# A graph-convolution and mixture-of-experts kernel: routing by maximum, index and scan operations, result weights gathered with the rows, second bias added in the expert loop

## Chip, cores and metric

One Trainium2 chip, one core. The metric is the device time of one execution in microseconds (us), the median of several runs.

## What is computed

1,250 nodes with 512 features, 20,000 edges. Two layers, each with a residual:

```python
h = gcn_conv(layernorm(x), W1, b1); h = relu(h)      # symmetric-normalised scatter-add over the edges
x = x + gcn_conv(h, W2, b2)
n = layernorm(x)
logits = n @ router_w.T + router_b                   # 8 experts
topk_val, topk_idx = top_k(logits, 2)
weights = softmax(topk_val)
cw = sum_k weights[k] * onehot(topk_idx[k])          # (1250, 8)
y_e = (silu(h1) * h2) @ fc2_w[e].T + fc2_b[e]        # h1, h2: the halves of n @ fc1_w[e].T + fc1_b[e]
out = x + sum_e cw[:, e] * y_e
```

## The kernel before

The nodes are padded to 1,280 and held as NT = 10 tiles of 128 rows. `graph_block` holds everything up to the routing, `expert_block` the experts. Each is a block of five instruction streams (SP, GpSimd, TensorE, ScalarE, VectorE) that meet at a barrier between the blocks (line 103 in the rows). All order is written out by hand, with semaphores; within an engine instructions run in the order of the code.

**Graph block.** A count matrix of the edges is built by one-hot products (`hot`, L969 and L535; `hot` is made by VectorE with one scalar of each partition from an fp16 row of 640). Then come the first aggregation (`aggregate1`, L573), the product with W2 (L593) and the second aggregation (`aggregate2`, L598). For each tile m it runs 20 products (L608), then four transposes of normalised tile m-2 (L422, called at L614), then the router's products of tile m-3 (L619), all into PSUM bank 1. Behind them VectorE (L1026 to L1043) adds the aggregate to the residual `xres` (L1028), takes mean and variance (L825, L826), waits for ScalarE's square root (`root`, L673), refines its reciprocal in five small steps and writes the normalised tile (`xn1`, L1040). SP stores it to `rows_dram` (L343). ScalarE's order is root of tile m, then the copy of transposed tile m out of PSUM (L777 to L782). After tile 4 VectorE also splits fc2's bias into parts for fp32r products (`split_fc2b`, L1007). `link` (L794) makes VectorE wait for its own last instruction.

**Routing** (L1052 to L1130) starts once all logits are there. VectorE finds the two largest logits by reductions, comparisons and index arithmetic over [128, 10, 8], and the softmax weights (Exp on ScalarE, L784). TensorE counts the ranks of all tokens within their experts (L628, L630) and the experts' totals (L634). VectorE turns totals into starts of whole 128-row tiles by comparisons with thresholds and three doubling steps (L1089 to L1101), and each token's rank into a place (L1102 to L1112). For both choices it writes one-hot matrices in fp32: `at_place` (place within a tile) and `in_tile` (which tile), the latter also times the token's number and times its weight (L1115 to L1121). TensorE multiplies them (L663, 40 fp32 products) into a table with, for each tile, its 128 token numbers and 128 weights. VectorE turns that into `tok_i`, `tok_w` and `next_i` (L1125 to L1129), and GpSimd gathers the first tile's rows (L407). Beside this, combined weights are transposed (L647), copied (L787) and multiplied with fc2's bias (L655), VectorE adds that to `xres` (`add_biases`, L1045) and SP stores `xres` to `out` (L349).

**Expert block.** A loop over 8 experts, and for each a loop over its tiles of 128 gathered rows (at least two; 25 in all in this input). TensorE (`tile`, L1317): 48 products for fc1 (three fp32r products per fp32 one, upper and lower parts), transposes of `a` (`turn`), 24 products for fc2 into bank Y, and within these the transposes of the next gathered tile. VectorE: `gate` and `up` (bias adds and product), lower parts of `a` and `x`, and the indices and weights of the tile (L1421, L1470, L1471). ScalarE: `weigh_y` of the tile before (bank Y times the row's weight, L1373), Silu, upper parts. GpSimd: scatter-add of weighted rows to `out` in HBM (L1267), gather of the tile after next (L1274). Weights of the next expert are split by ScalarE (upper, L1382) and VectorE (lower, L1426): chunks 3 to 5 in an expert's first tile, chunks 0 to 2 of the next expert right after it, before its second tile. The very first expert's chunks are all split ahead of its first tile. SP loads weight chunks and biases.

## Time and profile before

| | |
|---|---|
| median of 3 runs | 792.48 us (791.78 to 793.84) |
| the profiled execution | 794.08 us |
| its span | 792.1 us |
| TensorE busy | 724.2 us (91%) |
| VectorE busy | 468.9 us (59%) |
| ScalarE busy | 266.8 us (34%) |
| GpSimd busy | 92.8 us (12%) |

The span runs from the first to the last instruction and DMA of the profiled execution. PE is TensorE's matmuls, PEld its weight loads, DVE VectorE, ACT ScalarE, POOL GpSimd, SP SyncE; a "q" behind a name is that engine's sequencer. PEclk is TensorE's granted clock as a share of 2.4 GHz. Busy shares are averages over stages with different limits.

### The profile page before, as it was taken

What the parts mean: (1) busy time and instruction counts of PE and PEld (TensorE: products, weight loads), DVE (VectorE), ACT (ScalarE), POOL (GpSimd) and SP (SyncE); (2) the same over time, 40 slices, a digit from 0 to 9 for tenths busy, and PEclk for the clock granted to TensorE, in tenths of its full rate; (3) what the DMA queues carried; (4) which work ended last, traced back from release to release, by engine and by line L of the source; (5) the groups of instructions that cost most, each with busy time, mean ns of one, the idle gap of its engine ahead of it and who ended that gap; (6) DMA issues with size and microseconds to landing.
All of it is one profiled execution on the core that took longest, in us unless ns stands there. A gap on an engine that the chain in (4) does not pass through costs nothing.

```text
span 792.1 us, 10804 instructions
## 1 busy us (share of the span) xinstructions
PE 724.2 (91%) x3595; PEld 554.3 (70%) x3595; DVE 468.9 (59%) x895; ACT 266.8 (34%) x389; POOL 92.8 (12%) x84
## 2 busy tenths in 40 slices
PE   3876999799999984879999999999999999999994
PEld 1533545488978873668888888888878888888883
DVE  6888779632336657686337547457586766355331
ACT  5573122132320111334225344244444553141111
POOL 3000000000000000112112202212121212102111
PEclk9998999999999995579999999999999999999997
DMA  6000010000008110651175193394857651152111
GB/s 231 1 1 0 0 54 1 3 1 0 1 22 328 53 41 11 212 221 28 26 252 174 41 323 102 72 358 129 304 163 263 237 187 31 36 185 41 26 26 27
DMA packets 20585, 83.45 MB, mean 105 GB/s; under 512 B 3074, under 2 KB 3330, under 8 KB 13376
## 3 DMA queue, kind: packets, MB, share of 16 engines
q1 hardware_dynamic: 14832, 69.53, 23.0%
q0 software_dynamic: 5712, 13.37, 8.6%
q8 instruction: 26, 0.43, 0.2%
q14 instruction: 15, 0.12, 0.0%
HBM read 70.69 MB, written 12.20 MB: 105 GB/s over the span
## 4 chain that ended last, share of the span: by engine, by line
PE 55%; DVE 2%; issue 0%; ACT 0%; POOL 0%; DVEq 0%; POOLq 0%; ACTq 0%
PE ps L1328 50%; PE ps L1308 5%; DVE wlo_a L1426 1%; POOL out L1267 0%; DVE a L1441 0%; ACT ysb L1373 0%; DVE xlo L1416 0%; ACT t L1388 0%; DVE t L1432 0%; ACT xhi L1377 0%; DVEq L1226 0%; DVEq L1225 0%; DVEq L1439 0%; DVEq L1431 0%; POOLq L1298 0%
## 5 line engine op out<-in xcount | busy, mean ns | idle before, releaser
L1328 PE MATMUL ps<-whi,xlo 128*128 128x512 f32 x384 | 108.9, 406 | 0.0
L1328 PE MATMUL ps<-whi,xhi 128*128 128x512 f32 x384 | 106.2, 399 | 0.7 <-ACT xhi L1377 0.7
L1390 ACT ACTIVATE ahi<-ps 128x512 fp32r<-128x512 f32 x48 | 28.7, 598 | 178.3 <-PE ps L1308 178.3
L1328 PEld LDWEIGHTS ps<-whi,xhi 128*128 128x128 f32 x384 | 72.7, 190 | 18.6 <-ACT xhi L1377 1.1
L1328 PEld LDWEIGHTS ps<-whi,xlo 128*128 128x128 f32 x384 | 71.6, 192 | 15.4
L1426 DVE TENSOR_TENSOR wlo_a<-raw,whi 128x2048 fp32r<-128x2048 f32 x33 | 74.4, 2286 | 9.3 <-ACT whi L1382 9.3
L969 DVE TENSOR_SCALAR hot<-iota,key 128x640 bf16<-128x640 f16 x208 | 66.8, 381 | 16.4 <-PE ps L535 12.0
L1328 PE MATMUL ps<-wlo_a,xhi 128*128 128x512 f32 x256 | 71.6, 402 | 0.0
L1432 DVE TENSOR_TENSOR t<-ps,bias 128x512 f32<-128x512 f32 x48 | 33.1, 690 | 63.9 <-PE ps L1328 63.8
L535 PE MATMUL ps<-hot,stat_s 128*128 128x320 bf16 x416 | 67.4, 310 | 3.3 <-issue 0.9
L1267 POOL DMA_INDIRECT out<-ysb,row_i x25 | 57.0, 2279 | 78.5 <-ACT ysb L1373 78.5
L1445 DVE TENSOR_TENSOR alo<-ps,ahi 128x512 fp32r<-128x512 f32 x48 | 33.1, 690 | 55.5 <-ACT ahi L1390 55.5
L1274 POOL DMA_INDIRECT xg<-expert_inputs,next_i x25 | 26.8, 1073 | 289.1 <-DVE next_i L1421 287.1
L1328 PE MATMUL ps<-whi,alo 128*128 128x512 f32 x192 | 58.5, 406 | 0.0
L1328 PEld LDWEIGHTS ps<-wlo_a,xhi 128*128 128x128 f32 x256 | 49.3, 192 | 12.0
L1382 ACT ACTIVATE whi<-raw 128x2048 fp32r<-128x2048 f32 x31 | 56.9, 1906 | 0.0
L535 PEld LDWEIGHTS ps<-hot,stat_s 128*128 x416 | 34.7, 100 | 30.7 <-issue 17.8
L1328 PE MATMUL ps<-whi,ahi 128*128 128x512 f32 x192 | 55.4, 411 | 0.0
L1437 DVE TENSOR_TENSOR a<-ps,bias 128x512 f32<-128x512 f32 x48 | 33.0, 688 | 33.6 <-PE ps L1328 33.6
L1388 ACT ACTIVATE t<-t 128x512 f32<-128x512 f32 x48 | 30.1, 628 | 54.0 <-DVE t L1432 54.0
L440 PE MATMUL ps<-Wg,xnT 128*128 128x512 f32 x80 | 41.2, 656 | 6.9 <-ACT xnT L689 4.2
L1328 PE MATMUL ps<-wlo_a,ahi 128*128 128x512 f32 x152 | 41.7, 396 | 0.0
(236 smaller groups left out, 1045.5 us busy)
## 6 DMA issues: line engine op xcount, KB each, us to landing
raw<-in_wall SPq DMA_DIRECT2D x33, 1024.0 KB, 6.0
raw_b<-in_wall SPq DMA_DIRECT2D x15, 1024.0 KB, 6.4
bias<-in_fc1b SPq DMA_DIRECT2D x8, 1024.0 KB, 8.4
xres<-in_x SPq DMA_DIRECT2D x3, 768.0 KB, 6.4
expert_inputs<-xn SPq DMA_DIRECT2D x9, 256.0 KB, 2.0
out<-xres SPq DMA_DIRECT2D x9, 256.0 KB
Wg<-in_W SPq DMA_DIRECT2D x2, 1024.0 KB, 8.0
xg<-expert_inputs,next_i POOLq DMA_INDIRECT x26, 3.4
```

The source lines that it names most:

```text
L440: return pe.matmul(bank(H_BANKS[t]), xnT[:, t % 2, k, :], Wg[:, k, :], start=(k == 0), stop=(k == KD - 1))
L535: mm = pe.matmul(o[:, 0:HOTW // 2], of_source, hot[:, j, half * HOTW // 2:(half + 1) * HOTW // 2], start=False, stop=False, skip_group_che ...
L969: v.tensor_scalar(hot[:, j, :], iota[:, :], key[:, j:ET][:, bass.ds(i, 1)], float(-HOTW * b), ALU.subtract, ALU.is_equal).then_inc(hot_mad ...
L1267: pool.indirect_dma_start(out, bass.IndirectOffsetOnAxis(row_i[:, :], 0), ysb[:, :], None, compute_op=ALU.add).then_inc(y_added, 16)
L1308: tr = pe.transpose(to[:, k * P:(k + 1) * P], of[:, k * P:(k + 1) * P], ident[:, :])
L1328: mm = pe.matmul(o, l[:, k, :], w(e, c)[:, k, :], start=start and n == 0, stop=stop and n == len(steps) - 1)
L1382: act.activation(chunk(upper(e, c)), loaded(e, c), ACT.Copy).then_inc(hi_act, 1)
L1388: act.activation(t1[:, q, :], t1[:, q, :], ACT.Silu).then_inc(sl_made, 1)
L1426: v.tensor_tensor(chunk(lower(e, c)), loaded(e, c), chunk(upper(e, c)), ALU.subtract)\
L1432: v.tensor_tensor(t1[:, q, :], bank(2 * q), bias[:, e % 2, q, 0, :], ALU.add)\
L1437: v.tensor_tensor(a[:, q, :], bank(2 * q + 1), bias[:, e % 2, q, 1, :], ALU.add)\
L1445: v.tensor_tensor(alo[:, q, :, :].rearrange("p k n -> p (k n)"), bank(4 + q), ahi[:, q, :, :].rearrange("p k n -> p (k n)"), ALU.subtract)\
```

## The change

The diff is cut to what is added and to short removals; what is taken out besides is named in the text and stands in the code above.

- **Routing.** The logits of a tile go to one of three PSUM banks in turn, and VectorE chooses per tile (`choose`): bias add, `max` (the eight largest, in order), `max_index`. For the first six tiles this stands in the aggregation's loop, for the last four behind it. Padding rows get an index that matches no expert. Both choices are compared and multiplied in one operation each. The totals' products come before the ranks'. Rounding up to whole tiles is a maximum with an add and two shifts, the starts are one scan.
- **Table.** `at_place` and `in_tile` are fp16, made by 40 operations on one tile each with scalars of each partition; the table holds only token numbers; TensorE's 20 products wait for one tile each.
- **Weights.** `cw` (8 weights a row) is stored behind each row of `rows_dram`, whose rows are now 520 wide, so it comes with the gather (which waits for it). `tok_w` is gone.
- **Second bias.** The product of combined weights with fc2's bias, its transposes, `split_fc2b` and `add_biases` go. Instead SP loads each expert's bias to all partitions, VectorE adds it to bank Y at the start of the following tile (`add_bias2`), and ScalarE scales the sum in SBUF.
- **Order.** `out` gets `xres` during the aggregation. ScalarE copies tile m-2 after the root of tile m. The Exp and Silu tables are loaded ahead.

```diff
-        iota_g = sb("iota_g", [P, GT], F32)
+        iota_g = sb("iota_g", [P, GT], FP16)
...
+        at_place = at("at_place", [P, TOP, NT, P], FP16, CT_AT)
+        in_tile = at("in_tile", [P, TOP, NT, GT], FP16, CT_AT + TOP * NT * P * 2)
...
                 sp.wait_ge(xn_made, NT + t + 1)
-                sp.dma_start(rows_dram[t * P:t * P + n, :], xn1[0:n, t % 4, :]).then_inc(rows_stored[t % 4], 16)
+                sp.dma_start(rows_dram[t * P:t * P + n, 0:D], xn1[0:n, t % 4, :]).then_inc(rows_stored[t % 4], 16)
+                sp.wait_ge(agg2_out, t + 1)
+                sp.dma_start(out[t * P:t * P + n, :], xres[0:n, t, :]).then_inc(out_stored, 16)
+            sp.wait_ge(cw_made, 1)
+            full = (NT - 1) * P
+            sp.dma_start(rows_dram[0:full, D:ROW].rearrange("(t p) e -> p t e", p=P), cw[:, 0:NT - 1, :])\
+              .then_inc(cw_stored, 16)
+            sp.dma_start(rows_dram[full:N, D:ROW], cw[0:TAIL, NT - 1, :]).then_inc(cw_stored, 16)
             all_rows_stored(sp)
-            for t in range(NT):
-                n = P if t < NT - 1 else TAIL
-                sp.wait_ge(agg2_out, NT + t + 1)
-                sp.dma_start(out[t * P:t * P + n, :], xres[0:n, t, :]).then_inc(out_stored, 16)
...
             all_rows_stored(pool)
             pool.wait_ge(zero_out, 32)
+            pool.wait_ge(cw_stored, 32)
             pool.wait_ge(next_set, 1)
...
+                        if s >= 3:
+                            pe.wait_ge(lg_read, s - 2)
                         for k in range(KD):
-                            mm = pe.matmul(bank(1)[:, s * EX:(s + 1) * EX], xnT[:, s % 2, k, :], rwT[:, k, :],
-                                           start=(k == 0 and s == 0), stop=(k == KD - 1), skip_group_check=True)
+                            mm = pe.matmul(bank(LG_BANKS[s % 3])[:, s * EX:(s + 1) * EX], xnT[:, s % 2, k, :],
+                                           rwT[:, k, :], start=(k == 0), stop=(k == KD - 1), skip_group_check=True)
                         mm.then_inc(lg_ps, 1)
...
             mem = mem_b[:, :, :].rearrange("p t e -> p (t e)")
+            for t in range(NT):
+                mm = pe.matmul(bank(5)[:, 0:EX], ones_b[:, :], mem_b[:, t, :], start=(t == 0),
+                               stop=(t == NT - 1))
+            mm.then_inc(sums_ps, 1)
             pe.matmul(bank(2)[:, 0:NT * EX], below[:, :], mem, start=True, stop=False, skip_group_check=True)
             for s in range(1, NT):
                 mm = pe.matmul(bank(2)[:, s * EX:NT * EX], ones_b[:, :], mem[:, 0:(NT - s) * EX],
                                start=False, stop=(s == NT - 1), skip_group_check=True)
-            for t in range(NT):
-                mm = pe.matmul(bank(5)[:, 0:EX], ones_b[:, :], mem_b[:, t, :], start=(t == 0),
-                               stop=(t == NT - 1))
             mm.then_inc(rank_ps, 1)
...
+            for n in range(TOP * NT):
+                k, t = n // NT, n % NT
+                pe.wait_ge(spots_made, n + 1)
+                mm = pe.matmul(bank(1)[:, 0:GT], at_place[:, k, t, :], in_tile[:, k, t, :],
+                               start=(n == 0), stop=(n == TOP * NT - 1))
             mm.then_inc(table_ps, 1)
...
-            for m in range(NT):
-                root(6 + m, sd[:, m:m + 1], mv[:, m, 1:2])
+            def copy_xn1T(m):
                 act.wait_ge(xnT_ps, NT + m + 1)
                 if m >= 2:
                     act.wait_ge(lg_ps, m - 1)
                 act.activation(xnT[:, m % 2, :, :].rearrange("p k n -> p (k n)"), bank(6 + m % 2),
                                ACT.Copy).then_inc(xnT_made, 1)
+            for m in range(NT):
+                if m == NT - 1:
+                    copy_xn1T(m - 2)
+                root(6 + m, sd[:, m:m + 1], mv[:, m, 1:2])
+                if 2 <= m < NT - 1:
+                    copy_xn1T(m - 2)
+            copy_xn1T(NT - 2)
+            copy_xn1T(NT - 1)
+            act.preload_act_table(ACT.Exp)
             act.wait_ge(var_made, 6 + NT)
-            act.activation(mx[:, 3, :], mx[:, 2, :], ACT.Exp).then_inc(root_made, 1)
-            for t in range(NT):
-                act.wait_ge(cwT_ps, t + 1)
-                act.activation(cwT[:, t, :], bank(6 + t % 2)[0:3 * EX, 0:P], ACT.Copy)\
-                   .then_inc(cwT_made, 1)
+            act.activation(mx[:, 1, :], mx[:, 0, :], ACT.Exp).then_inc(root_made, 1)
+            act.preload_act_table(ACT.Silu)
...
+            def choose(t):
+                cols = slice(t * EX, (t + 1) * EX)
+                v.wait_ge(lg_ps, t + 1)
+                v.tensor_tensor(lg[:, t, :], bank(LG_BANKS[t % 3])[:, cols], rb_bc[:, :], ALU.add).then_inc(lg_read, 1)
+                v.wait_ge(lg_read, t + 1)
+                link(v.max(best[:, t, :], lg[:, t, :]))
+                return v.max_index(which[:, t, :], best[:, t, :], lg[:, t, :])
+            v.wait_ge(pool_made, 25)
...
             for m in range(NT):
+                if m >= 4:
+                    choose(m - 4)
...
+            for t in range(NT - 4, NT):
+                f = choose(t)
+            link(f)
+            v.tensor_tensor(mx[:, 0, :], best[:, :, 1], best[:, :, 0], ALU.subtract).then_inc(var_made, 1)
+            link(v.tensor_tensor(top[:, :, :, :], iota_e[:, :, :].unsqueeze(1).to_broadcast([P, TOP, NT, EX]),
+                                 which[:, :, 0:TOP].rearrange("p t k -> p k t").unsqueeze(3)
+                                 .to_broadcast([P, TOP, NT, EX]), ALU.is_equal))
+            v.tensor_tensor(mem_b[:, :, :], top[:, 0, :, :], top[:, 1, :, :], ALU.add).then_inc(mem_made, 1)
             v.wait_ge(root_made, 6 + NT)
...
+            link(v.tensor_scalar(mx[:, 2, :], mx[:, 1, :], 1.0, None, ALU.add))
+            v.wait_ge(sums_ps, 1)
+            v.reciprocal(wts[:, 0, :], mx[:, 2, :])
+            link(v.tensor_scalar(taken[:, 0, :], bank(5)[:, 0:EX], float(MIN_ROWS), float(P - 1), ALU.max, ALU.add))
+            v.tensor_tensor(wts[:, 1, :], wts[:, 0, :], mx[:, 1, :], ALU.mult)
+            link(v.tensor_scalar(taken[:, 1, :], taken[:, 0, :], P.bit_length() - 1, P.bit_length() - 1,
+                                 ALU.arith_shift_right, ALU.arith_shift_left))
+            v.tensor_tensor(sc8[:, :, :, :], top[:, :, :, :],
+                            wts[:, :, :].unsqueeze(3).to_broadcast([P, TOP, NT, EX]), ALU.mult)
+            link(v.tensor_tensor_scan(after[:, :], ones_f[:, 0:EX], taken[:, 1, :], 0.0, ALU.mult, ALU.add))
+            v.tensor_tensor(cw[:, :, :], sc8[:, 0, :, :], sc8[:, 1, :, :], ALU.add).then_inc(cw_made, 1)
+            link(v.tensor_tensor(base[:, :], after[:, :], taken[:, 1, :], ALU.subtract))
+            v.wait_ge(rank_ps, 1)
+            link(v.tensor_tensor(rank[:, :, :], bank(2)[:, 0:NT * EX].rearrange("p (t e) -> p t e", t=NT),
+                                 base[:, :].unsqueeze(1).to_broadcast([P, NT, EX]), ALU.add))
+            v.wait_ge(cw_made, 1)
+            link(v.tensor_tensor(sc8[:, :, :, :], top[:, :, :, :],
+                                 rank[:, :, :].unsqueeze(1).to_broadcast([P, TOP, NT, EX]), ALU.mult))
+            with nc.allow_low_precision(reason="whole numbers below 2 ** 13"):
+                f = v.tensor_reduce(slot[:, :, :], sc8[:, :, :, :], AX.X, ALU.add)
             link(f)
...
             v.tensor_scalar(part_i[:, 0, :, :], slot[:, :, :], P.bit_length() - 1, None, ALU.arith_shift_right)
             link(v.tensor_scalar(part_i[:, 1, :, :], slot[:, :, :], P - 1, None, ALU.bitwise_and))
...
+            link(v.tensor_scalar(part_f[:, :, :, :], part_i[:, :, :, :], 0.0, None, ALU.add))
+            for n in range(TOP * NT):
+                k, t = n // NT, n % NT
+                v.tensor_scalar(at_place[:, k, t, :], iota_p[:, :], part_f[:, 1, k, t:t + 1], None, ALU.is_equal)
+                v.tensor_scalar(in_tile[:, k, t, :], iota_g[:, :], part_f[:, 0, k, t:t + 1], token[:, t:t + 1],
+                                ALU.is_equal, ALU.mult).then_inc(spots_made, 1)
+            v.tensor_scalar(gstart[0:1, 0:EX], base[0:1, :], 1.0 / P, None, ALU.mult)
+            v.tensor_scalar(gstart[0:1, EX:EX + 1], after[0:1, EX - 1:EX], 1.0 / P, None, ALU.mult)
             v.wait_ge(table_ps, 1)
...
+            link(v.tensor_scalar(pad_at[:, :], bank(1)[:, 0:GT], 0.0, pad_row[:, :], ALU.is_equal, ALU.mult))
+            v.scalar_tensor_tensor(next_i[:, :], bank(1)[:, 0:1], -1.0, pad_at[:, 0:1], ALU.add, ALU.add)\
+             .then_inc(next_set, 1)
+            link(v.scalar_tensor_tensor(tok_i[:, :], bank(1)[:, 0:GT], -1.0, pad_at[:, :], ALU.add, ALU.add))
...
+                sp.dma_start(bias2[:, e % 3, :], fc2b[e:e + 1, :].rearrange("a n -> (a n)").partition_broadcast(P))\
+                  .then_inc(bias_in[e % 2], 16)
             def load_chunk(e, c):
                 sp.dma_start(loaded(e, c), wall[e * CH + c, :, :]).then_inc(slots_in[place(e, c)], 16)
+            sp.wait_ge(out_stored, 16 * NT)
...
-                pe.wait_ge(y_out, g + 1)
+                pe.wait_ge(y_sum, g + 1)
...
-                act.wait_ge(y_added, 16 * g + 16)
                 act.wait_ge(rows_set, g + 1)
-                act.wait_ge(y_ps, g + 1)
-                act.activation(ysb[:, :], bank(Y), ACT.Copy, scale=row_w[:, :]).then_inc(y_out, 1)
+                act.wait_ge(y_sum, g + 1)
+                act.activation(ysb[:, :], ysb[:, :], ACT.Copy, scale=row_w[:, :]).then_inc(y_out, 1)
...
+            def add_bias2(e, g):
+                v.wait_ge(y_added, 16 * g + 16)
+                v.wait_ge(y_ps, g + 1)
+                v.tensor_tensor(ysb[:, :], bank(Y), bias2[:, e % 3, :], ALU.add).then_inc(y_sum, 1)
+            def keep_next_w():
+                v.tensor_scalar(next_w[:, :], xg[:, D:ROW], 0.0, None, ALU.add)
...
                 late = new and e > 0
+                if new:
+                    v.wait_ge(bias_in[e % 2], 32 * (e // 2) + 32)
+                add_bias2(e - 1 if late else e, g)
                 if late:
                     lower_chunk(e, 3)
...
+                v.tensor_scalar(this_w[:, :], next_w[:, e:e + 1], 0.0, None, ALU.add).then_inc(w_kept, 1)
+                v.wait_ge(w_kept, g + 1)
                 v.wait_ge(x_loaded, 16 * g + 32)
+                keep_next_w()
                 set_next(g + 3)
                 v.wait_ge(y_added, 16 * g + 32)
                 v.tensor_scalar(row_i[:, :], tok_i[:, bass.ds(g, 1)], 0.0, None, ALU.add)
-                v.tensor_scalar(row_w[:, :], tok_w[:, bass.ds(g, 1)], 0.0, None, ALU.add)\
-                 .then_inc(rows_set, 1)
+                v.tensor_scalar(row_w[:, :], this_w[:, :], 0.0, None, ALU.add).then_inc(rows_set, 1)
...
+            total = v.value_load(gstart[0:1, EX:EX + 1], min_val=1, max_val=MAXT)
+            add_bias2(EX - 1, total)
```

## Rows read from the trace of the kernel before

**Rows 1.** Windows: length, busy us of PE, PEld, DVE, ACT, POOL (instructions), PEclk, DMA share, GB/s.

```profile
249.50:289.80 40.30, 40.30 (x218) 34.24 (x216) 23.55 (x76) 4.93 (x14) 0.00 (x0) 1.00 0.20 76
...
300.60:331.70 31.10, 18.80 (x82) 13.03 (x81) 22.27 (x75) 2.83 (x12) 1.20 (x2) 0.50 0.23 80
353.60:781.00 427.40, 427.40 (x1967) 343.25 (x1966) 241.43 (x325) 158.19 (x182) 76.41 (x47) 1.00 0.44 139
```

**Rows 2.** Timeline, end of the second aggregation: start us, length us, engine, line, operation.

```profile
287.40 2.43 PE L608 MATMUL ps<-hlo,CT 128*128 128x512 f32 x10
...
290.80 0.20 ACT L673 ACTIVATE sd<-mv 128x1 f32<-128x1 f32 x1
...
292.52 0.74 DVE L1028 SCALAR_TENSOR_TENSOR xres<-ps,dis,xres 128x512 f32<-128x512 f32 x1
...
292.66 0.66 PE L422 MATMUL ps<-ident,xn 128*128 128x128 f32 x4 [1.60 <-DVE xn L1040]
...
293.15 0.96 PE L619 MATMUL ps<-rwT,xnT 128*128 128x8 f32 x8
...
295.70 0.55 DVE L1040 TENSOR_SCALAR xn<-xres,mv,rs 128x512 f32<-128x512 f32 x1
...
297.21 3.42 PE L619 MATMUL ps<-rwT,xnT 128*128 128x8 f32 x16
```

**Rows 3.** Timeline, VectorE in the routing, 300 to 317 us.

```profile
300.67 0.24 DVE L1055 TENSOR_TENSOR lg<-ps,rb_bc 128x80 f32<-128x80 f32 x1 [4.42 <-PE ps L619]
300.94 0.24 DVE L1058 TENSOR_REDUCE mx<-lg 128x10 f32<-128x80 f32 x1
...
304.30 0.24 DVE L1069 TENSOR_TENSOR mem_b<-sc,valid 128x80 bf16<-128x80 f32 x1
...
311.04 0.17 DVE L1112 TENSOR_SCALAR part_f<-part_i 128x20 f32<-128x20 int32 x1
...
316.47 0.52 DVE L1120 TENSOR_TENSOR CTx<-CTx,wts 128x350 f32<-128x350 f32 x1
```

**Rows 4.** Timeline, two places where VectorE runs eight instructions of one kind back to back.

```profile
91.08 2.58 DVE L969 TENSOR_SCALAR hot<-iota,key 128x640 bf16<-128x640 f16 x8 [1.72 <-PE ps L535]
...
151.86 1.66 DVE L980 TENSOR_SCALAR diag<-ident,dis 128x128 f32<-128x128 f32 x8 [1.52 <-ACT CT L737]
```

**Rows 5.** Timeline, from the table's products to the expert block, 317 to 334 us.

```profile
317.70 5.33 PE L663 MATMUL ps<-CTx 128*128 128x70 f32 x24
...
323.90 0.15 DVE L1129 TENSOR_SCALAR next_i<-tok_i 128x1 int32<-128x1 int32 x1
...
324.96 1.16 POOL L407 DMA_INDIRECT xg<-expert_inputs,next_i  x1 [315.57 <-DVE next_i L1129]
...
328.90 1.88 DVE L1048 TENSOR_TENSOR xres<-xres,ps 128x512 f32<-128x512 f32 x3 [0.35 <-PE ps L655]
...
331.68 1.94 PE L1308 MATMUL ps<-ident,xg 128*128 128x128 f32 x8 [1.96 <-PEq L103]
```

**Rows 6.** The first gather's line, L407: its landing, from issue.

```profile
DMA to landing us min/median/max: 4.5/4.5/4.5
```

**Rows 7.** DMA issues of the whole span: number, size, median us from issue to landing.

```profile
xg<-expert_inputs,next_i POOLq DMA_INDIRECT x26, 3.4
out<-ysb,row_i POOLq DMA_INDIRECT x25, 6.2
...
rwT<-in_rw SPq DMA_DIRECT2D x1, 16.0 KB, 9.4
```

**Rows 8.** Timeline, an expert's second tile, 433 to 448 us.

```profile
434.60 6.70 DVE L1426 TENSOR_TENSOR wlo_a<-raw,whi 128x2048 fp32r<-128x2048 f32 x3 [0.93 <-ACT whi L1382]
...
442.66 0.69 DVE L1441 TENSOR_TENSOR a<-a,t 128x512 f32<-128x512 f32 x1 [0.17 <-ACT t L1388]
...
443.87 0.59 PEld L1308 LDWEIGHTS ps<-ident,a 128*128 128x128 f32 x4
```

**Rows 9.** Timeline, after the last tile's products.

```profile
781.21 0.69 ACT L1373 ACTIVATE ysb<-ps,row_w 128x512 f32<-128x512 f32 x1 [2.26 <-PE ps L1328]
```

More of the change, by code:

```diff
@@ L1133, in expert_block @@
 def expert_block(nc, outer, env):
[L1134 to L1136 removed]
+    wall, fc1b, fc2b, out = (env[k] for k in ("wall", "fc1b", "fc2b", "out"))
+    ident, raw, tok_i, xg, next_i, gstart, ps = (env[k] for k in (
+        "ident", "raw", "tok_i", "xg", "next_i", "gstart", "ps"))
     raw_in, next_set, x_loaded, out_stored, rows_dram = (env[k] for k in (
```

193 lines of the change are left out of this document (38 added, 155 removed).

## The prediction

> **What bounds the kernel now.** I first split the span into stretches [rows 1]. Each row gives a stretch's length, then each engine's busy time, TensorE's granted clock and the DMA share. From 353.6 us on TensorE is busy 427.40 of 427.40 us at clock 1.00: the expert tiles are bound by its matmuls. From 249.5 to 289.8 it is again busy throughout (second aggregation). Between them lies the routing. From 300.6 to 331.7 VectorE is busy 22.27 of 31.10 us and the clock is at 0.50: one result after another is handed between VectorE, TensorE, ScalarE and GpSimd. There every step is on the path that sets the end, so I read the timeline instruction by instruction (start, length, engine and line).
>
> **The change, part by part.** All times are of the one profiled execution.
>
> **Tail of the aggregation.** Its last product ends at 289.83 (287.40 + 2.43), but VectorE starts on that tile only at 292.52: ScalarE took the root for the tile before at 290.80, behind a copy that waits for TensorE [rows 2]. The change queues root m ahead of copy m-2, so the wait goes. From there to the normalised tile took 295.70 + 0.55 - 292.52 = 3.73 us: I get 293.6. The last transposes and two sets of logit products then took 4.38 us, to 300.63, at the lower clock, 1.2 GHz [rows 2]. One set of them took 0.96 us at 293.15, after TensorE had idled 1.60 us, against 1.71 in the last two: that is the full clock, 2.4 GHz, still. TensorE will now idle about 1.2 us before the last transposes. At 2.4 GHz the logits end at 295.8, at 1.2 GHz at 298.0. I take 296.2, nearer the first, as 1.2 us is nearer the idle time that kept the clock. **Minus 4.4 us (2.6 to 4.8).** The per-tile choice (bias add, maximum, index: about 0.7 us) lies beside TensorE's products for the first six tiles: VectorE is busy 23.55 of 40.30 us there [rows 1]. Uncovered, it would be 6 x 0.7 = 4.2 us. split_fc2b also goes, worth nothing for the same reason, and so do the three new small operations ahead of b2.
>
> **Choice.** From the last logit (300.63) to mem_b's end (304.54) is 3.9 us [rows 2, 3]: some fifteen operations, 0.24 us each for 80 elements and 0.03 more before the next may start (300.67 + 0.24 to 300.94). Afterwards: three linked operations on 8 columns, a difference, a comparison on 160 elements (0.24 + 80 more at about 1 ns = 0.33 us) and mem_b. A maximum or index operation is not in this trace. Its bounds are the 0.17 us of a 20-element operation and the 0.24 us of the 80-element reduction [rows 3]; I take 0.2, nearer in size to the first. 3 x 0.2 + 0.1 + 0.36 + 0.24 + latency is about 1.4 us. **Minus 2.5 us (2.3 to 2.6);** mem_b is done near 297.6.
>
> **Ranks to places.** From 304.54 to 311.24 it is 6.7 us [rows 3]. The scan, the shifts and the pairwise forms leave about twelve linked steps: 0.2 (e to 1 + e), 0.3 (wait for the sums, now TensorE's first products), 3 x 0.3, scan 0.2, base 0.36, rank 0.27, product and reduction 2 x 0.36, places 0.3, conversion 0.22: 3.4 us. **Minus 3.3 us (2.8 to 3.6).** The scan has no row either; on 8 elements it is bounded as the maximum is. The Exp table is loaded earlier, the Silu table too: both hidden already, nothing.
>
> **One-hot tables.** Eight large operations took 311.24 to 316.99 = 5.75 us [rows 3]. Forty small ones replace them. Back to back, eight with a per-partition scalar on 640 fp16 elements took 2.58 us, and eight on 128 fp32 elements 1.66 us [rows 4]. With the last one's full length (0.38 and 0.28 us) off, one each 0.31 and 0.20 us. So at_place (128 in fp16) is 0.17 and in_tile (35 elements, two scalars, as xn's 512) 0.17 to 0.23: a pair 0.37, twenty 7.4 us. **Plus 1.65 us (0.9 to 4.6);** the upper end has each instruction at its full length without overlap, 0.52 a pair. The Trainium skill ("VectorE: DVE Perf Modes", the TRN2 errata section) says that many small tiles each pay a fixed latency that one large tile pays once, which speaks against this step; that the rows' short instructions are mostly fixed time agrees with it. By its roughly 150 cycles an instruction at 0.96 GHz, 40 x 0.16 + 20 x 0.07 = 7.8 us, an estimate from that page.
>
> **Table products.** They end at 323.03 (317.70 + 5.33) [rows 5], 6.0 us after the last table: fp32, two values wide, two passes. Now each of 20 fp16 products follows its pair, so only the last is left, 0.2 us. **Minus 5.8 us.** The steps to next_i shrink from 1.02 us to 0.45. **Minus 0.55 us.** next_i is set near 309.1 instead of 324.05.
>
> **Gather and barrier.** The gather is issued 0.91 us after next_i and landed 4.5 us after issue [rows 5, 6], at 329.5. But TensorE starts on it at 331.68, since VectorE adds biases until 330.78 and SP stores rows behind it. Those adds are gone (out is stored during the aggregation, where DMA is 0.20 busy), so the landing decides: 309.1 + 0.91 + 3.4 (the median [rows 7]; no stores beside it now) + 0.05 = 313.45, i.e. 4.35 us against 7.63. **Minus 3.3 us (2.2 to 3.5).** GpSimd is done issuing at 311.2, so the barrier is passed before. GpSimd now also waits for the weights' store: two DMAs, 1,250 pieces of 32 bytes, issued near 299.5. The nearest rows: the load of rwT, 512 such pieces, landed in 9.4 us behind megabytes of other loads, and a row gather takes 3.4 us in all [rows 7]. Between those ends it lands at 302.9 to 309.7; I take 303, the gather being the nearer in time to an idle queue; hidden by 6 us. SP's new wait at the head of the expert block is for stores long done.
>
> Sum to the first expert tile: -4.4 - 2.5 - 3.3 + 1.65 - 5.8 - 0.55 - 3.3 = **-18.2 us**.
>
> **What the expert loop gives back.** VectorE adds fc2's bias (about 0.69 us, as the product a) [rows 8] ahead of each tile's first gate. (1) First tile: VectorE splits weights until the gate, TensorE waits: +0.7. (2) The tile after each expert's first: three weight splits run to 441.30, the gate and the rest follow at once, and a is ready at 442.66 + 0.69 = 443.35, while TensorE loads it at 443.87 [rows 8]. The cover is 0.52 us, so 0.17 shows, in seven such tiles: +1.2 (0 to 2.5). (3) In an expert's first tile and all others VectorE waits for TensorE before the gate: nothing. (4) After the last tile bias and scaling are in series, where only ScalarE's 0.69 stood [rows 9]: +0.7. The scatter-add of case 2 starts 4 us later, as ScalarE's scaling now stands behind VectorE's splits: from about 443.5, with 6.2 us to landing [rows 7], 449.7, before row_i is due near 451.8. The small copies of the weight column and the wait on them sit behind lower_x with TensorE 1 us from the tile's end: nothing. The two bias DMAs more per expert pair are wanted a whole tile later. **+2.6 us (0.7 to 4).**
>
> Together **-15.6 us**. The profiled execution took 794.08 us (span 792.1, 2.0 around it), 1.6 above the median of 792.48. So span 776.5, execution 778.5, and in the median **776.9 us**.
>
> **The rivals.**
> 1. The small instructions cost full length (+3.0), the lower clock stays on in the tail (+1.8), the gather lands in 4.5 us (+1.1): 783. For it: the shortest rows are nearly all fixed time. Against: the two runs of eight overlap. Chance 0.12.
> 2. The weights' store comes late. If rwT's 9.4 us were all its own, 1,250 pieces would take 9.4 x 1250 / 512 = 23 us, to 322.4 instead of 309.1: +13.3, 790. Against: that load stood behind others. The Trainium skill ("DMA: Bandwidth & Descriptors", Specifications) says that below 512 bytes the DMA engines read, modify and write, which speaks for this rival; no write of 32-byte pieces is in this trace. Chance 0.05.
> 3. The per-tile choice isn't hidden: +4.2, 781. It needs VectorE's 3.7 + 0.7 us a tile to exceed TensorE's 5.9; it doesn't. Chance 0.05.
> 4. **Slower:** bias add and scaling are exposed in all 25 tiles, not in eight. Place: between a tile's y and the a of the next. Price 25 x (0.69 + 0.68) = 34 us in place of 1.9: 809. It decides once the gate has no idle time ahead of it. For it: case 2 has only 0.52 us. Against: elsewhere the expert stretch leaves VectorE busy 241 of 427 us [rows 1]. Chance 0.04.
> 5. That the change doesn't do what it says: the table products stay two passes. They would still follow their pairs: no change in the sum.
>
> The forecast holds 0.74. About 0.3% (2.4 us) is what a measurement of this kernel can tell from no change. Rivals 1 and 3 are faster, 2 is on the border, 4 slower: faster 0.93, same 0.03, slower 0.04. Range 772.5 to 782.5: the bounds of the terms, which will not all fall on one side, and rival 3; it leaves out part of 1, 2 and 4.
>
> **What would show it.** Right: the last logit near 296, mem_b by 298, the first one-hot by 301.2, the last by 309, the gather issued near 310, expert transposes near 313.5, tile period unchanged but for 0.2 us in seven, last scatter-add 1.4 us after y. Wrong: GpSimd waiting for a DMA and not next_i; over 0.45 us a pair; clock 0.50 before 296; idle TensorE in every tile.

## The result and the profile after

The changed kernel takes **777.12 us** (median of 4 runs, 777.02 to 777.23), the kernel before, run beside it, 792.23 (791.78 to 793.84): a ratio of 0.9819, 95% interval 0.9802 to 0.9835, so 13.1 to 15.7 us off. The profiled execution took 777.02 us, its span 775.2, the mean granted clock 0.961 (0.951 before).

The windows of the same three stages as in [rows 1], of the kernel after:

```profile
249.50:289.80 40.30, 40.30 (x218) 34.30 (x217) 24.67 (x95) 4.83 (x14) 0.00 (x0) 1.00 0.36 132
296.90:314.60 17.70, 5.10 (x40) 2.85 (x41) 11.79 (x67) 1.49 (x2) 1.16 (x1) 0.50 0.09 18
336.50:763.40 426.90, 426.90 (x1969) 343.38 (x1967) 263.15 (x396) 159.83 (x182) 86.29 (x47) 1.00 0.45 144
```

In the aggregation VectorE has 19 instructions more and TensorE still no gap: the per-tile choice is hidden. The routing shrank from 31.1 to 17.7 us, still at clock 0.50. The expert tiles carry 21.7 us more of VectorE's work and are as full of TensorE as before.

The timeline of the kernel after, from the last aggregate to the first pair of one-hots:

```profile
291.67 0.20 ACT L646 ACTIVATE sd<-mv 128x1 f32<-128x1 f32 x1 [0.88 <-DVE mv L1016]
...
293.54 0.65 PE L417 MATMUL ps<-ident,xn 128*128 128x128 f32 x4 [1.31 <-DVE xn L1023]
...
294.04 2.86 PE L616 MATMUL ps<-rwT,xnT 128*128 128x8 f32 x16
...
297.13 0.17 DVE L993 MAX8 best<-lg 128x8 f32<-128x8 f32 x1
297.33 0.09 DVE L994 MATCH_VALUE_LOAD which<-best,lg 128x8 f32 x1
297.41 0.16 DVE L994 FIND_INDEX8 which<-best,lg 128x8 uint32<-128x8 f32 x1
...
298.05 0.24 DVE L1033 TENSOR_TENSOR mem_b<-top 128x80 bf16<-128x80 f32 x1
...
299.69 0.17 DVE L1047 TENSOR_TENSOR_SCAN after<-ones_f,taken 128x8 f32<-128x8 f32 x1
...
301.74 0.26 DVE L1064 TENSOR_SCALAR at_place<-iota_p,part_f 128x128 f16<-128x128 f16 x1
301.90 0.29 DVE L1065 TENSOR_SCALAR in_tile<-iota_g,part_f,token 128x35 f16<-128x35 f16 x1
302.10 0.25 DVE L1064 TENSOR_SCALAR at_place<-iota_p,part_f 128x128 f16<-128x128 f16 x1
```

The root now waits for VectorE's variance and no longer stands behind a copy that waits for TensorE. The last two sets of eight logit products take 2.86 us: the lower clock comes on inside them (granted clock 1.00 from 293.5 to 294.5 us, 0.50 from 295.0 on; they took 3.42 in [rows 2], all at 0.50). The index search is two instructions. One pair of one-hots starts 0.36 us after the other.

And from the last pair to the expert block:

```profile
309.11 0.21 PE L638 MATMUL ps<-in_tile,at_place 128*128 128x35 f16 x1
309.36 0.25 DVE L1072 TENSOR_SCALAR pad_at<-ps,pad_row 128x35 f32<-128x35 f32 x1 [0.20 <-PE ps L638]
309.65 0.16 DVE L1073 SCALAR_TENSOR_TENSOR next_i<-ps,pad_at 128x1 int32<-128x1 f32 x1
...
310.73 1.16 POOL L402 DMA_INDIRECT xg<-expert_inputs,next_i  x1 [301.73 <-DVE next_i L1073]
314.59 0.50 PEld L1262 LDWEIGHTS ps<-ident,xg 128*128 128x128 f32 x3 [5.38 <-DMA xg<-expert_inputs,next_i]
...
314.61 0.13 POOL L1240 IOTA row_i<- 128x1 int32 x1 [2.72 <-POOLq L107]
314.62 1.24 DVE L1441 CAST whi<-raw 128x2048 fp32r<-128x2048 f32 x1 [4.71 <-PEq L107]
```

Products follow their pairs, GpSimd waits for next_i and not for the weights' store (the bracket behind its line names what ended the idle time), and **all engines enter the expert block together** at 314.6, after the gather's landing (310.73 + 3.5 = 314.23). VectorE has idled 4.71 us by then, with six weight chunks to split.

The ledger by stage, in us. The first column is when the last aggregate product ends. Each of the others is the length from the event before it to its own: the end of the last logit product, of mem_b, of next_i, the start of TensorE's first transposes in the expert block, the end of the span. All are from one execution of each kernel; the kernels from order_alone on are those of the experiments below.

```
                       agg end  ->logits ->mem_b ->next_i ->transposes ->span's end
before                  289.83    10.80    3.91    19.51      7.63        460.4
after                   289.72     7.18    1.39    11.52      4.81        460.6
order_alone             288.80     6.23    3.92    19.51      7.62        460.2
no_bias_product         288.30    10.81    3.92    19.57      4.87        460.3
tables_fp32             286.76     7.46    1.40    13.23      4.76        459.7
tables_large            286.87     6.86    1.40     9.09      4.76        460.4
bias_after_up           286.82     6.54    1.40    11.51      4.84        458.6
weights_stored_4x       289.93     7.05    1.40    11.52      4.19        461.3
moved_64_bytes          291.48     6.23    1.40    11.51      4.14        460.8
gather_behind           288.01     8.16    1.39    11.52     10.36        460.1
loads_after_rows        288.28     7.28    1.39    11.52      5.56        460.5
..._split_first         289.98     7.04    1.40    11.52      5.50        454.1
large_up_write          288.74     8.17    1.40     9.09      4.13        460.7
all_parts               286.71     6.73    1.40     9.08      5.59        453.6
```

The aggregation's end lies between 286.7 and 291.5, though few of these kernels touch what is ahead of it. From there the logits take 6.2 to 8.2 us in the kernels with ScalarE's new order. The three columns from mem_b to the transposes repeat within about 0.1 us in kernels that share the code in question. So **I judge parts by the columns, and by the totals only where they differ by several us.**

### The profile page after: what moved, and what is told of

Its sections match the earlier page's. It is cut to its first block, busy times and chain, and to the rows that moved or that the text cites. A ratio compares the mean times of both kernels' runs of the same rounds, so it can differ in the third digit from the quotient of the medians.

```text
span 775.2 us, 10826 instructions
## 1 busy us (share of the span) xinstructions
PE 707.8 (91%) x3555; PEld 542.7 (70%) x3555; DVE 484.8 (63%) x995; ACT 265.9 (34%) x379; POOL 102.2 (13%) x83
## 4 chain that ended last, share of the span: by engine, by line
PE 55%; DVE 2%; issue 0%; ACT 0%; DVEq 0%; POOL 0%; POOLq 0%; ACTq 0%
PE ps L1282 51%; PE ps L1262 5%; DVE wlo_a L1387 1%; POOL out L1221 0%; DVE xlo L1368 0%; DVE ysb L1375 0%; ACT xhi L1330 0%; ACT ysb L1326 0%; DVE a L1402 0%; ACT t L1341 0%; DVEq L1457 0%; DVEq L1177 0%; DVEq L1176 0%; DVEq L1373 0%; DVE row_i L1436 0%
## 5 line engine op out<-in xcount | busy, mean ns | idle before, releaser
L1228 POOL DMA_INDIRECT xg<-expert_inputs,next_i x25 | 40.5, 1618 | 260.2 <-DVE next_i L1382 260.2
L1221 POOL DMA_INDIRECT out<-ysb,row_i x25 | 53.1, 2123 | 97.9 <-ACT ysb L1326 97.9
L1282 PEld LDWEIGHTS ps<-whi,alo 128*128 128x128 f32 x192 | 36.2, 189 | 7.5
```

The lines of the kernel that those rows point to most:

```text
L1221: pool.indirect_dma_start(out, bass.IndirectOffsetOnAxis(row_i[:, :], 0), ysb[:, :], None, compute_op=ALU.add).then_inc(y_added, 16)
L1228: pool.indirect_dma_start(xg[:, :], None, rows_dram, bass.IndirectOffsetOnAxis(next_i[:, :], 0)).then_inc(x_loaded, 16)
L1282: mm = pe.matmul(o, l[:, k, :], w(e, c)[:, k, :], start=start and n == 0, stop=stop and n == len(steps) - 1)
```

## The experiments

Every kernel's ratio is to the kernel before on the same chip, with its 95% interval.

**order_alone**: ScalarE's order changed in the kernel before.

```diff
             for m in range(NT):
-                root(6 + m, sd[:, m:m + 1], mv[:, m, 1:2])
-                act.wait_ge(xnT_ps, NT + m + 1)
...
+                if m == NT - 1:
+                    copy_xn1T(m - 2)
+                root(6 + m, sd[:, m:m + 1], mv[:, m, 1:2])
+                if 2 <= m < NT - 1:
+                    copy_xn1T(m - 2)
```

> The kernel before, with nothing changed but ScalarE's order: root of tile m ahead of the copy of transposed tile m-2. My theory (the stall of VectorE behind ScalarE's late root is a part of its own): the last logit moves from 300.63 to about 296.9, as in the changed kernel, so 3.7 us off, about 788.5. The clock decides the rest: if the lower clock is granted through both last products as well, 2.6 us off (789.6); if the full one is kept throughout, 4.8 (787.4). Rival: the wait was hidden by the last product of TensorE anyway, and the time stays within 0.5 us of the kernel before.

788.26 us, 0.9958 (0.994 to 0.9975). The stretch to the logits fell from 10.80 to 6.23 us, all other columns stand. The timeline of this kernel shows why it is 1.0 us shorter than in the changed kernel:

```profile
292.63 0.66 PE L422 MATMUL ps<-ident,xn 128*128 128x128 f32 x4 [1.32 <-DVE xn L1048]
...
293.12 1.91 PE L619 MATMUL ps<-rwT,xnT 128*128 128x8 f32 x16
```

The same 16 products after the same idle time (1.31 or 1.32 us) took 1.91 us here, 2.54 in tables_large, 2.86 in the changed kernel, 3.14 in tables_fp32 and 3.42 in gather_behind: full clock throughout, the fall inside them, or the lower clock throughout. The part is real. By the ledger the clock makes it 2.6 us (10.80 to 8.17) to 4.6 us (10.80 to 6.23).

**no_bias_product**: the kernel before without fc2's bias (the product, its transposes and adds are left out), out stored during the aggregation.

```diff
-            add_biases(0, 3)
...
-            add_biases(3, NT)
```

> The kernel before without the product of combined weights with fc2's bias, its transposes and its adds; out is stored during the aggregation. It leaves fc2's bias out of the result. Law of the barrier (in the changed kernel all engines enter the expert block 2.7 us after GpSimd's issue of the gather ended): the issue ends near 326.1 here, so the experts start near 328.8 in place of 331.7, 2.9 us off. Law of the landing (my prediction's): the gather lands 3.4 us after it is issued near 325, so the start is at 328.4. With the barrier all engines start within 0.1 us of each other; with the landing TensorE starts later than the others, by its wait for the rows. Rival: neither, since VectorE's adds lay beside the gather: no gain. About 789.5 by the first two.

788.93 us, 0.9968 (0.9951 to 0.9985). From next_i to the transposes 4.87 us in place of 7.63. The gather landed in 3.6 us (4.5 in [rows 6]), and all engines entered together. The timeline of this kernel:

```profile
323.51 1.16 POOL L405 DMA_INDIRECT xg<-expert_inputs,next_i  x1 [314.20 <-DVE next_i L1118]
327.43 1.28 ACT L1382 ACT_TABLE_LOAD   x1 [24.58 <-PEq L103]
327.44 1.57 PEld L1296 LDWEIGHTS ps<-ident,xg 128*128 128x128 f32 x8 [6.07 <-DMA xg<-expert_inputs,next_i]
```

So the 2.8 us belong to the removed product and its adds, where the prediction had 3.3, and what holds the start now is the block's end. What that waits for shows in the eight kernels of the ledger that end the block with the gather and have no bias product: this one, the changed one and six of the later ones. Their rows landed 3.47 to 3.59 us after the issue began. The first transposes stood 0.37 us behind the landing in all eight, but 2.68 to 2.81 us behind the issue's end. So the block's end follows the landing.

**tables_fp32** and **tables_large**: the changed kernel's table in fp32, and its 40 small instructions as six large ones.

```diff
-        at_place = at("at_place", [P, TOP, NT, P], FP16, CT_AT)
+        at_place = at("at_place", [P, TOP, NT, P], F32, CT_AT)
```

```diff
-            for n in range(TOP * NT):
...
+            over = lambda a, n: a.unsqueeze(2).to_broadcast([P, NT, n])
+            for k in range(TOP):
...
+                v.tensor_tensor(at_place[:, k, :, :], iota_p[:, :].unsqueeze(1).to_broadcast([P, NT, P]),
+                                over(part_f[:, 1, k, :], P), ALU.is_equal)
...
+                v.tensor_tensor(in_tile[:, k, :, :], in_tile[:, k, :, :], over(token[:, :], GT),
+                                ALU.mult).then_inc(spots_made, 1)
```

> The changed kernel with the one-hot tables, iota_p and iota_g in fp32 again: the 20 pairs of small VectorE instructions stay, TensorE's 20 products follow them in two passes each. My prediction's rival 5 says that the products still follow their pairs: then it costs only what longer elements cost VectorE, about 0.04 us a pair, 0.7 us in all, 777.9. If two passes take TensorE longer than VectorE's pair (0.44 us against 0.36), TensorE becomes the bound of this stretch, 1.7 us more, 778.9. If the fp32 product were what the 5.8 us were owed to, it would cost several us, 781 or more.

> The changed kernel with the 40 small VectorE instructions replaced by six large ones in fp16 (three for each choice), TensorE waiting for each choice's ten tiles. My term was 7.4 us for the small ones (7.3 measured). In the kernel before eight large ones in fp32 took 5.75 us; six of them at the same rate per element take about 4.8 us, with 0.7 to 1.3 us for the ten products left behind: 5.5 to 6.1 in place of 7.6, so 1.5 to 2.1 us off, about 775.2. Rival: the small ones are right, since the scalar form reads two fp16 elements at once and the large form does not, and then the products come late: 0 to 1 us more, 777 to 778.

tables_fp32: 778.07 us, 0.9841 (0.9825 to 0.9857), mem_b to next_i 13.23 in place of 11.52: +1.71. A pair took 0.41 us, yet the 20 products ran from 299.62 to 308.37, 0.44 each, and ended 1.15 us after the last pair: TensorE's two passes are the bound. In the kernel before, the products ended 6.0 us after the last table. Following the pairs, they end 1.15 us after the last pair in fp32 and 0.27 in fp16.

tables_large: 771.84 us, 0.9771 (0.9748 to 0.9794), the column 9.09: 2.4 us less (the rest of the difference in the totals lies ahead of the last logit, which this edit doesn't touch). Its timeline:

```profile
298.57 0.52 DVE L1065 TENSOR_TENSOR in_tile<-iota_g,part_f 128x350 f16<-128x350 f16 x1
299.01 1.48 DVE L1067 TENSOR_TENSOR at_place<-iota_p,part_f 128x1280 f16<-128x1280 f16 x1
300.41 0.51 DVE L1070 TENSOR_TENSOR in_tile<-in_tile,token 128x350 f16<-128x350 f16 x1
...
303.25 0.48 PE L638 MATMUL ps<-in_tile,at_place 128*128 128x35 f16 x10 [1.79 <-DVE in_tile L1070]
```

Six instructions end after 4.62 us (7.32 for the forty), and the ten products left behind take 0.48. **The form that the change chose is the slower one.** in_tile has 35 elements, so each of its twenty small instructions pays mostly its fixed time: one took 0.29 us, and a large one of ten times the elements 0.52. The rule that the prediction drew from the Trainium skill ("VectorE: DVE Perf Modes", the TRN2 errata section), small tiles pay the latency each, agrees. That the products no longer follow one by one costs almost nothing.

**bias_after_up**: fc2's bias add moved behind up(0), and ScalarE's scaling of y behind its first Silu.

```diff
-                add_bias2(e - 1 if late else e, g)
...
                 up(0)
+                add_bias2(e - 1 if late else e, g)
```

> The changed kernel with fc2's bias add behind up(0) in VectorE's order, in place of ahead of gate(0), and ScalarE's scaling behind the first Silu. In my prediction the add ahead of the gate costs 0.69 us in the very first tile, 0.17 in each of the seven second tiles (0.07 measured), and 0.7 behind the last tile. The end stays as it is here. Expected: 0.7 off in the first tile and 0.5 in the second tiles, 1.2 us in all, 775.9. Rival: the add now stands behind a(0) or in front of the lower part that the turns wait for, and y's bank comes free later, so that TensorE waits in every tile: a period over 18.16 us, 1 us or more slower in all.

774.96 us, 0.9784 (0.9757 to 0.9812). From the end of the first tile's splits to the ready a: 2.06 us (327.62 to 329.68) in place of 2.75 (331.12 to 333.87), 0.7 off. A period is the time from the end of one tile's fc2 products to the end of the next tile's. The second tiles' periods fell from between 18.23 and 18.25 us to the 18.16 of the others, 0.6 in seven. That makes 1.3; the last column fell by 2.0, as the clock rose earlier in the first tile. In large_up_write the same edit left the column at 460.7: its first tile took 1.1 us longer (granted clock 0.50 from 332 to 336 us, where this kernel had 0.81), and one later tile took 18.86 us.

**weights_stored_4x** and **moved_64_bytes**: the weights' store four times, with a small write by GpSimd that shows the landing; and that write with 64 bytes of padding ahead of the expert buffers.

```diff
-            pool.wait_ge(cw_stored, 32)
+            pool.wait_ge(cw_stored, 128)
+            pool.memset(landed[:, :], 1.0)
```

```diff
+        sb("moved", [P, 16], F32)
```

> The changed kernel with the token weights' store made four times (three times to a spare area), GpSimd's gather waiting for all eight DMAs, and a small write by GpSimd right behind that wait, which shows when they have landed. My prediction: one store lands near 303 (bounds 302.9 to 309.7), hidden by 6 us. If a store costs 1 to 2 us of queue time, the four land by 306 to 309 and next_i at 309.8 still decides: the start of the experts and the time stay within 0.5 us. If rival 2 holds (9.4 us for 512 pieces of 32 bytes, so 23 us for 1,250), the four take some 90 us and the experts start near 395, 80 us slower. Between these the probe gives the price: landing time less 300.2, over four.

> The changed kernel with 64 bytes of padding ahead of the expert block's buffers, so that the upper weights stand at the address that they have in the kernel before; the small write by GpSimd behind the wait for the weights' store is in too. Plain tiles took 18.22 us before and 18.16 after, which my prediction has no term for. If the address is what makes the difference, the plain period is 18.22 here and the time 1.5 us longer (778.6). If it is something else that the change took away (ScalarE's reading of bank Y, or the first store to out), the period stays 18.16 and the time 777.1 within 0.7. The probe shows the single store landed between 302 and 304 by my prediction, after 309 by rival 2.

777.11 us (one run) and 775.59 us, 0.9778 (0.9744 to 0.9812). GpSimd's timeline, first of weights_stored_4x, then of moved_64_bytes:

```profile
307.71 0.10 POOL L408 MEMSET landed<- 128x1 f32 x1 [298.68 <-DMA more_weights<-cw]
310.20 1.16 POOL L410 DMA_INDIRECT xg<-expert_inputs,next_i  x1 [2.40 <-DVE next_i L1081]
```

```profile
303.56 0.11 POOL L403 MEMSET landed<- 128x1 f32 x1 [294.68 <-DMA expert_inputs<-cw]
310.92 1.16 POOL L405 DMA_INDIRECT xg<-expert_inputs,next_i  x1 [7.25 <-DVE next_i L1076]
```

mem_b ended at 299.11 and 298.38. One store had landed 4.45 us after mem_b, four 9.33 us: 1.6 us for each more, of which SP takes 1.05 to issue its two DMAs. Rival 2 (23 us a store) is gone, and the store has 7 us to spare. Both show something else: next_i ended at 309.90 and 310.62, and the gather began **0.30 us later, where it took 0.92** in the changed kernel. The small write between the two waits saves 0.6 us, and the engines start 0.6 us sooner. Why, no run tells.

With the address moved, plain tiles took 18.18 us, against 18.16 after and 18.22 before. The small write is not the reason, since weights_stored_4x has it too and took 18.16. Four-product groups follow each other at 0.933 us in a tile's first products before and with the address moved, at 0.929 after. So the buffers' address has a part in the faster tiles, 0.02 of the 0.06 us; what makes the rest stays open.

**gather_behind**, **loads_after_rows**, **loads_after_rows_split_first**: the first gather moved behind the barrier; then SP's loads held until it has landed; then weights split ahead of the rows' parts.

```diff
-            pool.indirect_dma_start(xg[:, :], None, rows_dram,
-                                    bass.IndirectOffsetOnAxis(next_i[:, :], 0)).then_inc(x_loaded, 16)
...
+            pool.indirect_dma_start(xg[:, :], None, rows_dram,
+                                    bass.IndirectOffsetOnAxis(next_i[:, :], 0)).then_inc(x_loaded, 16)
             pool.iota(row_i[:, :], pattern=[[0, 1]], base=N, channel_multiplier=1)
```

```diff
+            sp.wait_ge(x_loaded, 16)
             load_bias(0)
```

```diff
-            copy_x(1)
-            for c in range(2, CH):
+            for c in range(2, 5):
                 upper_chunk(0, c)
+            copy_x(1)
+            upper_chunk(0, 5)
...
+            for c in range(2):
+                lower_chunk(0, c)
             v.wait_ge(x_loaded, 16)
```

> The changed kernel with the first gather moved from the end of the graph block to the start of the expert block. In the changed kernel all engines enter the expert block together, 2.7 us after GpSimd's issue of the gather ended, and 3.9 after it began. Theory of the barrier: the block's end waits for GpSimd to finish what it has issued; without the gather ahead of it, the barrier falls about 1 us after next_i (310.8), weight splits start there, TensorE's first transposes at issue plus 3.4 us as before (about 314.9), and the first tile's splits have a start of 3.5 us: VectorE's 8 splits no longer bound the first tile so much. Weight splits at 310.8 and x at 315 give 0 to 1.5 us off, near 776.4. Theory of my prediction (the landing decides): the transposes wait for the landing in either place, so the start and the time stay within 0.5 us. Rival: the gather is issued later, behind the barrier and beside VectorE's splits, at 3.0 us an issue in place of 1.16: 2 us slower, 779.

> The kernel gather_behind, and SP's bias and weight loads at the head of the expert block now wait until the first gathered rows have landed. In gather_behind the gather took 8.9 us from its issue to landing, in place of 3.5. Theory of contention: it stood behind the megabytes of bias and weight loads that SP issued from 309.69, 0.8 us ahead of it; without them it lands 3.5 to 4.2 us after issue, and TensorE starts 4.9 to 5.6 us after next_i (10.36 in gather_behind, 4.81 in the changed kernel). Rival: GpSimd writes the gather's descriptors late because VectorE's casts run beside it (its issue took 1.75 us in place of 1.16); then the landing stays at 7 us or more after the issue.

> loads_after_rows, and the weight chunks are split ahead of the gathered rows' own parts (ScalarE chunks 2 to 4, VectorE the lower parts of chunks 0 and 1). In the changed kernel VectorE begins the first splits only at the barrier (314.62) and ends them at 331.1, after TensorE has done its part (328.9). Here it begins about 0.6 us after next_i, 4.2 us earlier, and the first gate can start when TensorE is done: 2 to 4 us off the changed kernel, if the gather lands as before; 774 by the median. Rival: the gather's issue meets VectorE's splits and takes 3 us, or ScalarE's splits ahead of x hold TensorE up (each 1.9 us): no gain.

gather_behind: 780.08 us, 0.9838 (0.9811 to 0.9865), slower than the changed kernel, for a reason that I had not listed. Its timeline:

```profile
308.92 0.16 DVE L1071 SCALAR_TENSOR_TENSOR next_i<-ps,pad_at 128x1 int32<-128x1 f32 x1
...
309.69 0.36 SPq L1183 DMA_DIRECT2D bias<-in_fc1b  x1
309.72 2.36 DVE L1441 CAST whi<-raw 128x2048 fp32r<-128x2048 f32 x2 [0.54 <-PEq L107]
...
310.45 1.75 POOL L1238 DMA_INDIRECT xg<-expert_inputs,next_i  x1 [301.45 <-POOLq L107]
...
319.44 1.97 PE L1262 MATMUL ps<-ident,xg 128*128 128x128 f32 x8 [10.84 <-DMA xg<-expert_inputs,next_i]
```

The barrier passes 0.6 us after next_i, so it was the gather at the block's end that held it. But the gather lands 8.9 us after issue, behind loads whose first was issued 0.8 us ahead of it. loads_after_rows (776.26, one run) holds the loads back and leaves the casts beside the issue (1.75 us again): landed in 4.1 us. So it was the loads. The last column stayed at 460.5: the earlier barrier alone gave nothing there, as VectorE cast two chunks and then waited for the rows.

loads_after_rows_split_first: 770.77 us, 0.9727 (0.9689 to 0.9765). The last column is 454.1, 6.5 us less than after, more than the 2 to 4 that I gave. Timelines of the second half of the first tile, after and in this kernel:

```profile
333.92 1.12 PE L1262 MATMUL ps<-ident,a 128*128 128x128 f32 x4 [4.95 <-DVE a L1402]
334.69 2.06 PE L1282 MATMUL ps<-whi,xlo 128*128 128x512 f32 x4
```

```profile
330.37 0.66 PE L1263 MATMUL ps<-ident,a 128*128 128x128 f32 x4 [0.77 <-DVE a L1404]
330.79 1.17 PE L1283 MATMUL ps<-whi,xlo 128*128 128x512 f32 x4
```

TensorE's wait for VectorE fell by 4.2 us, and the lower clock behind that wait (2.06 us for four products, 1.17 here) went with it. This kernel has the earlier barrier and the new order of the splits together. The new order behind the late barrier wasn't run, so how much it would give alone is not shown.

**large_up_write** (tables_large, bias_after_up and the small write) and **all_parts** (that and loads_after_rows_split_first), with no edit of their own.

> Three parts together on the changed kernel: the tables by six large instructions (2.4 us off from mem_b to next_i in tables_large), fc2's bias added behind up(0) (1.8 us off from the first expert transposes to the end in bias_after_up), and a small write by GpSimd between its waits for the weights' store and for next_i (in weights_stored_4x and moved_64_bytes the gather's issue then began 0.30 us after next_i in place of 0.92, so 0.6 off). If they add up: mem_b to next_i 9.1 us, next_i to the first transposes 4.2, from there to the end 458.6, 4.8 us less than the changed kernel, 772.3 if the clock falls as in the profiled execution of it; the stretch ahead of the routing has been up to 3 us shorter in other executions, so 769.3 to 772.3. Rival: they overlap (the gain of the bias's place is bound by the same splits), and 1.2 us of it is lost.

> large_up_write and loads_after_rows_split_first together. If they add up, it is 2 to 3.4 us faster than large_up_write (the write's 0.6 us is lost, since the gather is issued behind the barrier): about 769, or 766 where the clock falls late. Rival: with the tables and the gather earlier, SP's loads of the next expert's chunks, now later by the wait for the rows, come too late for the splits in the first tile, and the time is no better than large_up_write.

large_up_write: 771.10 us, 0.9749 (0.9717 to 0.978); the columns of next_i and the transposes add up (9.09 and 4.13). The 2.0 of the last one is lost again, most of it in the first tile at the lower clock (1.1) and in the one longer tile (0.7). **all_parts: 766.75 us, 0.9697 (0.9667 to 0.9728)**, the fastest, 10 us under the changed kernel by the medians and 12.1 by the profiled executions. Of these 12.1, 2.4 lie in the table and 7.0 in the last column, 0.8 are given back by the later issue, and 3.5 lie ahead of the last logit, which no part of it touches.

## Why the prediction held, step by step

Forecast 776.9 us, measured 777.12, with errors of both signs inside. My sum was made on the profiled execution of before, which lies 1.6 us above its median; that of after lies on its own. Between these two the span fell by 16.9 us where I had 15.6. So the sum was 1.3 us short, the medians hide it, and that the totals agree within 0.2 us is in part luck. By the profiled executions:

- **Tail of the aggregation**, -4.4 forecast: the logits end at 296.90 and not 296.2, -3.7. Every row up to the last transposes came as forecast (xn at 293.49 for 293.6); the clock is what I sized too high. The granted clock was 0.50 from 295.0 us on, and 0.50 before 296 was one of my signs of being wrong. My two bounds from the last aggregate product to the last logit, 6.0 us at the full clock and 8.2 at the lower one, frame what the ledger shows (6.23 to 8.17).
- **Choice**, -2.5: 3.91 to 1.39, right. Of the operations without a row the maximum took 0.17 us, the index 0.09 + 0.16, and the scan of the next step 0.17.
- **Ranks to places**, 3.4 us: 3.45, right.
- **One-hot tables**, 7.4 us: 7.32, right, and the part that a better form takes back.
- **Last product and next_i**, 0.2 and 0.45: 0.27 and 0.48. next_i stands at 309.81 for 309.1, all of it the clock's 0.7.
- **Gather and barrier**, 4.35 us: 4.81. The step that failed in its wording is "GpSimd is done issuing at 311.2, so the barrier is passed before". It wasn't: all engines are held until 0.4 us after the landing. For TensorE this is 0.4 us; VectorE sits idle for 4.7 us. Filled with casts alone this idle time was worth nothing (loads_after_rows), and with two of the splits put ahead of the rows' parts 6.5 us.
- **First tile**, +0.7: 18.61 to 19.30, right.
- **Second tiles**, +0.17 each, 1.2 in all: 0.08 each, 0.6. The add is in the way as forecast (bias_after_up), the size was off: in one of them, a is ready at 426.35 + 0.69 = 427.04, the weight load waits 0.31 us for it and starts at 427.10, and the period grows by 0.08.
- **Plain tiles**, "nothing": 0.06 us less each, 1.4 over the loop if the second tiles are counted from 18.16 too. Not in my sum at all. From the first tile's first turn to the last y it is 1.3 less, where I had 1.2 more: 0.6 - 1.4, and 0.5 less for the rest of the first tile, at a mean granted clock of 0.77 where it was 0.74.
- **After the last tile**, +0.7: y to the scatter-add 2.57 for 1.71, +0.9. The 1.4 us that I gave as a sign of being right left out the 0.9 us that pass between the scaling's end and the scatter-add in both kernels.

By the start of the experts I had 18.2 us and got 17.1; of the give-back I had 2.6 and got 0.3 (0.7 - 1.3 + 0.9). The two errors have opposite signs, so the total looks better than its parts. No rival came whole: pairs took 0.36 and not 0.52 us, the store was early, the choice hidden, no idle TensorE in plain tiles. The part of rival 1 on the clock came by 0.7 of its 1.8 us, and in full in gather_behind and large_up_write (8.16 and 8.17 us to the logits). Rival 5's reason was wrong: in fp32 the products would not keep up with the pairs (+1.7).

## What to carry to other kernels

A chain of dependent steps can be costed to a few tenths by its rows, but read the clock's part as a range: the same products after the same idle time took 1.91 to 3.42 us. When a stage ends at a barrier, ask what else the barrier holds: the rows gathered for TensorE hid 4.7 us of VectorE's idle time. Moving the barrier pays only with work put into that time (460.6 to 460.5 without, to 454.1 with it). A DMA moved later needs the queue it lands in looked at: it went from 3.5 to 8.9 us.

## What the hardware showed unexpectedly

- GpSimd's gather issue takes 0.99 us alone and up to 3.01 when it begins beside one of VectorE's weight splits (`wlo_a<-raw,whi`, two inputs in SBUF). In the expert blocks before and after there are 50 such issues: the nine that began with a split under way took 2.64 to 3.01 us (one before, eight after), the 41 others 0.99 to 1.00. In the changed kernel's expert tiles:

```profile
417.61 6.70 DVE L1387 TENSOR_TENSOR wlo_a<-raw,whi 128x2048 fp32r<-128x2048 f32 x3 [0.46 <-ACT whi L1335]
417.77 3.00 POOL L1228 DMA_INDIRECT xg<-expert_inputs,next_i  x1 [10.07 <-DVE next_i L1382]
```

  In the same tile of the kernel before the issue began at 416.12 and the split at 416.57, and the issue took 0.99: it decides which begins first. The long issue ends at 420.77, 0.9 us after the first of the three splits (2.29 us each). The change put two small copies and a wait ahead of next_i. The Trainium skill ("SBUF — State Buffer", "SBUF: two separate sides") says that a VectorE operation with two SBUF inputs and a GpSimd operation that reads SBUF exclude each other; the 3.00 us agree, if the gather's reading of its row numbers is such a read, which no run here shows. No gap of TensorE follows here.
- A small write by GpSimd between two waits made the gather after them start 0.6 us sooner, in three kernels.
- Each further store of 1,250 pieces of 32 bytes adds 1.6 us until the landing, not the 23 us of the upper bound.
- A block that ends with a gather lets no engine on before the rows have landed: TensorE started 0.37 us behind the landing in eight kernels. Without the gather the barrier passed 0.6 us after next_i.
